# First expert layer in two sets of eight tiles, the first routed inside the attention's last batch

### What is the reference?

```python
x = x + _L0_xattn_ref(_layernorm(x), ctx_1024, ...)        # 8 batches of 256 tokens
x = x + _L0_ffn_ref(_layernorm(x), ...)
# _L0_ffn_ref:
scores = sigmoid(x_flat @ gate.T + bias)                   # 2048 x 9
top_scores, selected = top_k(scores, 2)
top_scores = top_scores / (sum(top_scores) + 1e-20)
cw = einsum('tk,tke->te', top_scores, one_hot(selected))
for e in range(9):
    h = silu(x_flat @ ew1[e].T) * (x_flat @ ew3[e].T)      # hidden size 352
    out = out + cw[:, e:e + 1] * (h @ ew2[e].T)
x = x + _L1_xattn_ref(ctx_1024, _layernorm(x), ...)
x = x + _L1_ffn_ref(x, ...)
```

### What was edited?

The 16 tiles become two sets of eight, each with its own list of at most 24 blocks, its own two scratches and its own routing, so 48 blocks are computed instead of 40. The steps of the first set's routing are spread over head steps 0 to 7 of the attention's last batch; of its 16 scatters four are issued in that batch, six in the closing step and six behind it. The second set's routing is spread over the first 14 of the blocks, with its 16 scatters beside them; its rows are loaded once block 20 is stored. The gathers of the first set are issued when its six groups of four blocks are stored, and its results are added to x at blocks 34 to 41; those of the second follow behind the last block. The running sum over tiles is no longer made on VectorE but by accumulating matmuls. Cut to its core:

```diff
-BLOCKS = 2 * NT + E0 - 1
+SET = NT // 2
+SET_BLOCKS = 2 * SET + E0 - 1
+SET_GROUPS = SET_BLOCKS // 4
+BLOCKS = 2 * SET_BLOCKS
 GROUPS = BLOCKS // 4
...
@@ SyncE @@
-            sp.wait_ge(scattered2, 32 * NT)
-            for q in range(GROUPS // 2):
-                load(xs2[:, 8 * q:8 * q + 8, :], xs_dram.rearrange("(t p) d -> p t d", p=P)[:, 8 * q:8 * q + 8], xs_in[q])
-            load(W1raw[:, 0:INNER], a["Wq"], w1_in)
...
+            def fetch_blocks(s):
+                sp.wait_ge(scattered2, 32 * SET * (s + 1))
+                for q in range(SET_GROUPS):
+                    g = SET_GROUPS * s + q
+                    load(xs2[:, 4 * g:4 * g + 4, :], xs_dram[s].rearrange("(t p) d -> p t d", p=P)[:, 4 * q:4 * q + 4], xs_in[q])
+
+            sp.wait_ge(pv_done, 2 * H0 * B)
+            fetch_blocks(0)
             for g in range(GROUPS):
                 sp.wait_ge(y2_copied, 4 * g + 4)
...
+                if g == SET_GROUPS - 2:
+                    fetch_blocks(1)
+                    load(W1raw[:, 0:INNER], a["Wq"], w1_in)
+                    load(W1raw[:, INNER:], a["Wkv"], w1_in)
+                    load(Wout, a["Wout"].rearrange("(v p) d -> p v d", p=P), w1_in)
...
@@ GpSimd @@
+            def scatter(s, first, n):
+                pool.wait_ge(places_ready, s + 1)
+                pool.wait_ge(xn_kept, B // 2 * (s + 1))
+                for m in range(first, first + n):
+                    t, k = SET * s + m // 2, m % 2
+                    pool.indirect_dma_start(xs_dram[s], bass.IndirectOffsetOnAxis(place_i[:, k * NT + t:k * NT + t + 1], 0), xn_all[:, t, :], None).then_inc(scattered2, 16)
+
+            def gather(s):
+                for r in range(3):
+                    pool.wait_ge(y2_out[r], 16 * ((SET_GROUPS * (s + 1) + 2 - r) // 3))
+                for t in range(SET * s, SET * (s + 1)):
+                    for k in range(2):
+                        pool.indirect_dma_start(yg2[s][:, k, t % SET, :], None, ys_dram[s], bass.IndirectOffsetOnAxis(place_i[:, k * NT + t:k * NT + t + 1], 0)).then_inc(gathered[t // 4], 16)
...
+                    if new and not more and h in (9, 10, 11, 13):
+                        if h == 9:
+                            pool.wait_ge(zeroed2, 16 * GROUPS)
+                        scatter(0, {9: 0, 10: 1, 11: 2, 13: 3}[h], 1)
+                    if not new and h in (3, 8):
+                        scatter(0, {3: 4, 8: 7}[h], 3)
             over_batches(pool, step)
...
+            scatter(0, 10, 2 * SET - 10)
+            scatter(1, 0, 2 * SET)
+            gather(0)
+            gather(1)
             inverse_roots(8, 8)
...
@@ VectorE: in the attention's head steps @@
+                    if not old and h == 3:
+                        number_blocks()
+                    if new and not more:
+                        if h == 1:
+                            add_bias(0)
+                        if h == 2:
+                            pick_top(0)
+                        if h == 3:
+                            pick_index(0)
+                        if h == 4:
+                            pick_experts(0)
+                        if h == 6:
+                            keep_ranks(0)
+                            count_blocks(0)
+                        if h == 7:
+                            place(0)
+                    if not new and h == 1:
+                        own_blocks(0)
...
@@ VectorE: in the loop over the blocks, i from 0 to BLOCKS + 1 @@
+                if i == 3:
+                    add_bias(1)
+                if i == 5:
+                    pick_top(1)
+                if i == 6:
+                    pick_index(1)
+                if i == 7:
+                    pick_experts(1)
+                if i == 9:
+                    keep_ranks(1)
+                if i == 10:
+                    count_blocks(1)
+                if i == 11:
+                    place(1)
+                if i == 12:
+                    own_blocks(1)
+                if i in (13, 14):
+                    share_weights(i - 13)
+                if 34 <= i < 42:
+                    combine2((i - 34) // 4, (i - 34) % 4 // 2, (i - 34) % 2 * 2, 2)
...
@@ ScalarE @@
+            def squash(s):
+                act.wait_ge(gate_biased, s + 1)
+                part = score9[:, SET * s:SET * s + SET]
+                act.activation(part, part, ACT.Sigmoid).then_inc(gate_sig, 1)
...
+                    if new and not more and h == 1:
+                        squash(0)
             over_batches(act, step)
-
-            act.wait_ge(gate_biased, 1)
-            act.activation(score9, score9, ACT.Sigmoid).then_inc(gate_sig, 1)
...
+                if i == 4:
+                    squash(1)
...
@@ TensorE @@
+            def gates(s):
+                pe.wait_ge(next_copied, (B - 1, B + 1)[s])
+                for t in range(SET):
+                    i = mm(gate_bank[s][:, t], xmT[:, (SET * s + t) * P:(SET * s + t + 1) * P], gateT, start=True, stop=True)
+                i.then_inc(gate_made, 1)
+
+            def rank(s):
+                pe.wait_ge(chosen_ready, s + 1)
+                mm(gate_bank[s], before, chosen, start=True, stop=False)
+                for d in range(1, SET + 1):
+                    i = mm(gate_bank[s][:, d:], ones[:, :], chosen[:, 0:SET + 1 - d], start=False, stop=(d == SET))
+                i.then_inc(rank2_made, 1)
...
             def turn_x(g):
-                if g % 2 == 0:
-                    pe.wait_ge(xs_in[g // 2], 16)
+                pe.wait_ge(xs_in[g % SET_GROUPS], 16 * (g // SET_GROUPS + 1))
...
+                    if i == SET_BLOCKS:
+                        pe.wait_ge(owners_ready, 2)
...
+                    if i == 3:
+                        gates(1)
+                    if i == 4:
+                        pe.wait_ge(gate_biased, 2)
+                    if i == 9:
+                        rank(1)
+                    if i == 10:
+                        pe.wait_ge(rank_read, 2)
```

More of the change, by code:

```diff
@@ L189, in build @@
         y2 = work[:, 3712:5248].rearrange("p (r n) -> p r n", r=3)
-        compared = work[:, 5248:5248 + BLOCKS * E0]
+        compared = work[:, 5248:5248 + SET_BLOCKS * E0]
         xn_all = shared[:, 0:NT * D].rearrange("p (t d) -> p t d", t=NT)
         xs2 = late[:, 0:BLOCKS * D].rearrange("p (t d) -> p t d", d=D)
-        yg2 = late[:, 0:2 * NT * D].rearrange("p (k t d) -> p k t d", k=2, d=D)
+        yg2 = [late[:, 4096 * s:4096 * s + 2 * SET * D].rearrange("p (k t d) -> p k t d", k=2, d=D) for s in range(2)]
         P1 = work[:, 0:4 * TB * KV].rearrange("p (r t k) -> p r t k", r=4, t=TB)
@@ L232, in build @@
         rstds = tiny(8).rearrange("p (r t) -> p r t", r=2)
-        block_no = tiny(BLOCKS)
-        block_rows = tiny(NT)
+        block_no, owner_f = tiny(SET_BLOCKS), tiny(SET_BLOCKS)
+        block_rows = tiny(SET)
         earlier = tiny(E0 * E0).rearrange("p (e f) -> p e f", e=E0)
-        chosen = tiny(NT * E0).rearrange("p (t e) -> p t e", e=E0)
-        prefix = tiny(2 * NT * E0).rearrange("p (r t e) -> p r t e", r=2, e=E0)
+        chosen = tiny((SET + 1) * E0).rearrange("p (t e) -> p t e", e=E0)
+        ranks = tiny((SET + 1) * E0).rearrange("p (t e) -> p t e", e=E0)
         n_blocks, first_block, past_block = tiny(E0), tiny(E0), tiny(E0)
@@ L265, in build @@
         sums = sb("sums", [P, 2, NT, E1])
-        xs_dram = nc.dram_tensor("xs_scratch", [BLOCKS * P, D], F32, kind="Internal").ap()
-        ys_dram = nc.dram_tensor("ys_scratch", [BLOCKS * P, D], F32, kind="Internal").ap()
+        xs_dram, ys_dram = ([nc.dram_tensor(f"{n}s_scratch{s}", [SET_BLOCKS * P, D], F32, kind="Internal").ap() for s in range(2)] for n in "xy")
         xe_dram = nc.dram_tensor("xe_scratch", [E1 * CAP, D], F32, kind="Internal").ap()
@@ L304, in build @@
         xn_kept, chosen_ready, rank2_made, owners_ready, places_ready = sems("xn_kept chosen_ready rank2_made owners_ready places_ready")
-        zeroed2, scattered2 = sems("zeroed2 scattered2")
-        xs_in = [sem(f"xs_in{q}") for q in range(GROUPS // 2)]
+        zeroed2, scattered2, rank_read = sems("zeroed2 scattered2 rank_read")
+        xs_in = [sem(f"xs_in{q}") for q in range(SET_GROUPS)]
         x2_turned, x2_copied, up1_made, up3_made, silu_done, h2_ready = sems("x2_turned x2_copied up1_made up3_made silu_done h2_ready")
@@ L334, in head_of @@
             return 4 * (i // 4) + 2 * (i % 2) + i // 2 % 2
+        gate_bank = [w[:, o:o + (SET + 1) * E0].rearrange("p (t e) -> p t e", e=E0) for w, o in ((FIN, 0), (PO, 2 * P))]
         SA, TU, KB, VB, OB, WB = banks[0:2], banks[2:4], banks[4], banks[5], banks[6], banks[7]
@@ L427, in _ @@
             over_batches(sp, step)
-            sp.wait_ge(scattered2, 32 * NT)
-            for q in range(GROUPS // 2):
-                load(xs2[:, 8 * q:8 * q + 8, :], xs_dram.rearrange("(t p) d -> p t d", p=P)[:, 8 * q:8 * q + 8], xs_in[q])
-            load(W1raw[:, 0:INNER], a["Wq"], w1_in)
```

(148 more changed lines are left out.)

33 lines of the change are left out of this document (2 added, 31 removed).

### Where does the old version spend its time?

One profiled execution on the slowest core, in us unless ns is written; L12 is line 12 of the kernel. 1 busy time (PEld: TensorE's weight loads), 2 busy tenths in 40 slices (PEclk: granted clock), 3 DMA queues, 4 the chain that ended last, 5 costly groups with the idle time before them and its releaser, 6 DMA issues.

```text
span 1309.5 us, 24501 instructions
## 1 busy us (share of the span) xinstructions
PE 998.8 (76%) x7224; PEld 693.1 (53%) x7224; DVE 807.0 (62%) x2516; ACT 630.6 (48%) x1468; POOL 520.4 (40%) x785
## 2 busy tenths in 40 slices
PE   1384999999994039950289999999999999994090
PEld 1262666666663027740166666666666666663080
DVE  3583999999993114424777777777777777755011
ACT  0362677767771014410366666666666666651020
POOL 3342666767762630027233333333333333321404
PEclk9586999999996569975599999999999999995595
DMA  4259555555630151011000000000000000004212
GB/s 153 86 139 317 155 154 171 173 149 163 176 90 1 40 169 34 25 41 48 1 1 1 2 1 0 0 0 0 0 0 0 0 0 1 1 1 129 61 33 62
DMA packets 85751, 84.33 MB, mean 64 GB/s; under 512 B 9090, under 2 KB 77318, under 8 KB 85184
## 3 DMA queue, kind: packets, MB, share of 16 engines
q1 hardware_dynamic: 81872, 76.07, 20.0%
q0 software_dynamic: 3824, 7.58, 2.1%
HBM read 55.48 MB, written 11.53 MB: 51 GB/s over the span
## 4 chain that ended last, share of the span: by engine, by line
PE 48%; POOL 6%; DVE 5%; issue 5%; ACT 3%; DMA 2%; POOLq 0%; DVEq 0%; ACTq 0%; SPq 0%
PE bank L1174 10%; PE bank L1394 8%; PE bank L1445 8%; PE bank L1361 5%; PE bank L1362 3%; PE bank L1363 3%; POOL late L561 2%; PE bank L1348 2%; PE bank L1454 2%; POOL xs_scratch L555 2%; PE bank L1330 2%; PE bank L1331 2%; ACT work L1124 1%; PE bank L1502 1%; PE bank L1493 1%
## 5 line engine op out<-in xcount | busy, mean ns | idle before, releaser
L573 POOL TENSOR_SCALAR work<-work,small 128x512 f32<-128x512 f32 x256 | 174.1, 692 | 357.7 <-DVE small L868 357.7
L1174 PE MATMUL bank<-const,work 128*128 128x128 f32 (+1 forms) x1224 | 174.3, 284 | 123.6 <-DVE work L621 90.3
L1174 PEld LDWEIGHTS bank<-const,work 128*128 128x128 f32 (+1 forms) x1224 | 145.6, 145 | 150.5 <-DVE work L621 87.9
L891 DVE TENSOR_REDUCE small<-bank 128x1 f32<-128x512 f32 x256 | 164.8, 686 | 87.6 <-PE bank L1394 87.6
L1124 ACT ACTIVATE work<-bank,small 128x512 f32<-128x512 f32 x256 | 174.5, 686 | 82.5 <-DVE small L891 82.5
L702 DVE CUSTOM_DVE_ANT_0 late<-bank,work 128x256 f32<-128x256 f32 x512 | 186.1, 419 | 35.4 <-DMA work<-in_mask 19.0
L514 POOL TENSOR_SCALAR late<-late,small 128x256 f32<-128x256 f32 x256 | 120.9, 483 | 103.6 <-DVE small L702 102.5
L1027 ACT ACTIVATE late<-turned 128x512 f32<-128x512 f32 x256 | 138.1, 591 | 25.1 <-PE turned L1174 23.3
L1174 PE MATMUL turned<-const,late 128*128 128x128 f32 x1024 | 144.4, 283 | 7.1 <-ACT late L1027 5.2
L1394 PE MATMUL bank<-keys,high 64*128 64x512 f32 x768 | 124.0, 428 | 5.8 <-ACT work L1124 5.0
L1174 PEld LDWEIGHTS turned<-const,late 128*128 128x128 f32 x1024 | 111.7, 143 | 28.4 <-ACT late L1027 4.8
(11 more groups left out here) (219 smaller groups left out, 1664.9 us busy)
## 6 DMA issues: line engine op xcount, KB each, us to landing
work<-in_mask SPq DMA_DIRECT2D x128, 256.0 KB, 3.8
qk<-high SPq DMA_DIRECT2D x128, 64.0 KB, 2.1
qk<-planes SPq DMA_DIRECT2D x128, 64.0 KB, 2.1
xs_scratch<-zeros SPq DMA_DIRECT2D x10, 256.0 KB, 3.0
late<-xs_scratch SPq DMA_DIRECT2D x5, 512.0 KB, 6.7
ys_scratch<-work SPq DMA_DIRECT2D x10, 256.0 KB, 2.3
ffnw<-in_W SPq DMA_DIRECT2D x2, 1024.0 KB, 7.3
ffnw<-in_W SPq DMA_DIRECT2D x8, 256.0 KB, 7.1
```

What stands on the lines that cost most here:

```text
L573: pool.tensor_scalar(P1[:, n, t, :], P1[:, n, t, :], rc1[:, n, t:t + 1], 1.0, ALU.mult, ALU.mult).then_inc(p1_ready, 1)
L891: dve.tensor_reduce(nm1[:, 2 * (p % 2) + r, t:t + 1], SA[r][:, :], X, ALU.max, negate=True).then_inc(nm1_ready, 1)
L1174: return pe.transpose(dst, src, ident)
```

### What were the times without the change?

| what | us |
|---|---|
| time, median of 3 runs (lowest to highest) | 1312.99 (1311.44 to 1314.69) |
| the profiled execution's own time | 1311.31 |
| its span | 1309.5 |
| last copy of the attention ends (ScalarE, L1043) | 411.44 |
| 16 gate products begin, end (L1302) | 411.49, 418.49 |
| first scatter issue starts (GpSimd, L555) | 431.81 |
| first product of a block starts (TensorE, L1330) | 479.97 |
| last product of a block ends (L1348) | 574.33 |
| first gather issue starts, last ends (GpSimd, L561) | 577.77, 619.46 |
| first scores of the cross attention start (L1394) | 653.37 |

### What did the forecast say?

It took the blocks as bound by TensorE, 2.29 us each. Terms of -53, -21, +18.3, +7, +7 and +3 summed to -38.7 us of 1313, giving 1274 us, range 1263 to 1288.

### Did it help?

Faster: a run takes 3.4% less time than it did.

The changed kernel takes 1267.83 us (median of 4 runs, 1267.00 to 1270.49), the kernel before beside it 1313.17 us: a ratio of 0.9659, with a 95% interval from 0.9639 to 0.9678. That is 45.3 us less.

A forecast was written before the change was run, and what follows sets the result against it.

The forecast's parts named there:

- The wait ahead of the blocks: Attention's end to first block product: 68.5 us falls to about 15 to 16 us, 53 us saved.
- The gathers: Behind the blocks only the last 16 gathers remain; 16 x 1.30 us = 21 us saved.
- The attention: Last batch: about 6 us of VectorE routing, two table changes and scatters between GpSimd's subtractions lengthen it by 7 us.
- Eight more blocks: Block stage: eight blocks more at 2.29 us each cost 18.3 us.
- The second set's work in the blocks: Second set's gate, rank, table changes and VectorE steps sit in the chain of the blocks: 7 us added.
- the wait for its rows: Among the blocks: second set's load, issued only after block 20, lands some 3 us after its first rows are wanted.
- The cross attention's normalisation: Behind the last gather: layer normalisation stays, its inverse roots still behind all gathers in GpSimd's queue; no saving.
- The way to the other side: Stalls among blocks drop TensorE's clock to 0.5; twenty blocks give back 44 us, kernel 1318 us; slower given 0.02.
- The table changes: ScalarE's function table: two changes within the attention's 7 us, others within the second set's 7 us; no separate size.

### Why was the prediction right, and which of its sizes were off?

The change makes the kernel 45 us faster (1313.2 to 1267.8 us) because two holes in which TensorE had almost nothing to do became shorter: the one ahead of the blocks went from 68.5 to 12.6 us, the gathers behind them from 41.7 to 19.9 us. Routing and scattering the first eight tiles inside the attention's last batch is worth 23.0 us: with that work put back behind the attention, and all else as changed, the kernel took 1290.9 us. Gathering the first set's results beside the second set's blocks is worth 22.0 us: with the gathers put back behind all blocks it took 1289.8 us. With both put back it took 1311.3 us, the old time within 2 us. Both placements need the split, but the split by itself earns about what it costs: in that last kernel the wait ahead of the blocks was 27.4 us shorter than before, and the block stage 28.7 us longer.

The prediction gave 1274 us, with a range of 1263 to 1288, so the time lay inside, 6 us below the forecast. Its points in turn:

- **The wait ahead of the blocks: 53 us saved.** It was 56.0 us (68.5 us down to 12.6). The mechanism was right: six scatters, one landing and one load are what is left. The size was off by about 1 us in each of three places: the issue of the last scatter was counted twice, once among the scatters and once in the 2.2 us of its landing; the load was taken at 4 us, but a piece of four blocks took 2.9 us where one of eight had taken 4.1; and the first of the six scatters starts 1.0 us ahead of the attention's end, not at it. Against that, the 1.2 to 2.2 us that the forecast left over for the turning and the copy ahead of the first product were 2.0 us.
- **The gathers: 21 us saved.** 21.7 us in the trace. The prediction's price of 1.30 us each became 1.25 us; with all 32 put back behind the blocks of the changed kernel they took 40.6 us, before 41.7 us.
- **The attention: 7 us longer.** 6.8 us by the ends, 5.9 us when the start of the kernel is left out. That the size came out right is in part luck, for the causes named for it (routing on a VectorE that is busy for 18.01 of 20 us, table changes, scatters) left out TensorE's own products. By the distance from one head step to the next, the step with the gate products is 0.9 us longer and the four from the rank products on 2.0 us together, where the rank products alone take 2.1 us on the chain of waits. So some 3 us go with TensorE's products, and VectorE's steps behind the rank add nothing that shows. The step with the sigmoid is 1.8 us longer; with a copy in the sigmoid's place that step was as before, and the whole attention 1.3 us shorter. A late step and the closing step, both behind scatters, are 1.0 us longer together; without the ten scatters they were as before, but the gate and sigmoid steps were 0.7 us longer in that execution, so the attention was only 0.4 us shorter. The share of TensorE's products is read from the traces; no kernel was run that moves them alone.
- **Eight more blocks: 18.3 us.** With 48 blocks in one set in the kernel before, the time rose by 18.2 us and the block stage by 19.5 us.
- **The second set's work in the blocks 7 us, and the wait for its rows 3 us.** Together the runs show 8.7 us of the predicted 10: 122.6 us of block stage against 113.9 us for 48 blocks in one set. The wait itself was 2.7 us. The products behind it ran slowly, as the granted clock stood at 0.79 in the 8 us around it: from the end of the wait to the last product it took 62.9 us, against 61.5 us in the kernel with the first set routed behind the attention, where the clock stayed at 1.00. That leaves about 4.6 us for the work that was put at 7; its gate and rank products take 1.9 and 2.1 us of TensorE, and with the sigmoid a copy the stage was 1.0 us shorter, which is within what this stage differs by from kernel to kernel. The reason given for the wait, a load issued only after block 20, is one of two: the store ahead of that load left its queue at 487.23 us and the last scatter landed at 487.34 us, so that either alone would have set it.
- **The cross attention's normalisation is not moved.** Last gather to first scores: 33.9 us before, 33.8 us after.
- **The way to the other side**, a clock that falls back among the blocks and costs 44 us, did not come about. The clock was 0.50 in the 11.8 us ahead of the blocks and 1.00 from 440 to 487 us; the one wait in the middle took it to 0.79 for 8 us.
- **The table changes** stood in the sum without a price of their own. Two of them in the last batch cost 1.3 us. The Trainium skill, page "ScalarE: Activation LUTs", section "What ACT_TABLE_LOAD costs", puts a switch at 2.66 us, 1.28 us of load and 1.38 us of drain. This trace agrees with the load; the sigmoid in the last batch starts 0.01 us behind it, and the load itself 0.02 us behind the activation before, which leaves no room for such a drain, so here the measurement decides.

So the two main savings came about as forecast; the causes of the longer attention were only in part the ones named, and the second set's work was put some 2 us too high. The term that was off by most is the wait ahead of the blocks, by 3.0 us. With 0.7 us on the gathers and 0.3 us on the attention and the blocks (35.3 us predicted, 35.0 measured) that is 4 of the 6 us by which the forecast was high. The rest lies between the spans of the two profiled executions, 42.8 us apart, and the medians, 45.3 us apart, with runs of the changed kernel spread over 3.5 us.

### What carries over to other kernels?

A stage that waits for a list of all its input can be cut in two even when the cut costs more padding, if the transfers between the stages are issued one after the other by an engine with room elsewhere: here eight more blocks and the second set's work cost 28 us, which shorter scatters ahead of the blocks paid for. The cut alone earned next to nothing (1311.3 us against 1313.1); only the placement of the first half's routing before, and of its gathers after, did. So price each placement by itself: count what is left behind the last dependency (six scatters, one landing, one small load), and count each item once.

### What did the runs show of the hardware?

- The scatters and gathers take as long as GpSimd takes to issue them one after the other, while the DMA engines are busy for 0.19 to 0.27 of the time where no block runs beside them. In the median it is 1.26 us from one to the next for a scatter and 1.25 us for a gather of 128 rows of 512 bytes, the same beside blocks as alone. In the kernel before, whose calls carry a bounds check, the medians were 1.28 and 1.30 us; that the check makes the difference was not tried by itself, nor were rows of another size.
- Ten such issues in GpSimd's queue between its subtractions, busy for 69% of the time before the change, lengthened the attention by 0.4 us net between two traces. The two places behind such issues, a late head step and the attention's closing step, were longer by 1.1 us (2.52 us against 1.90, and 17.09 against 16.63).
- A single wait of 2.7 us in the middle of full activity cost clock in most traces, but not in all. Six kernels have this wait at the join of the two sets. In five of them (2.70 to 2.74 us, and 3.25 us with the copy in the sigmoid's place) the granted clock in the 8 to 9 us around it was 0.67 to 0.80 and the products behind it ran slowly; from the end of the wait to the last product they took 62.8 to 64.4 us. With the first set alone routed behind the attention, a wait of 2.68 us was followed by a granted clock of 1.00, and that stretch took 61.5 us. What makes the difference was not tried. First lines of the timeline of the changed kernel, where six products take 1.49 us behind the wait, then of the kernel with the first set routed behind the attention, where they keep the 0.83 us that they had before it:

```profile
490.42 1.12 PE L1270 MATMUL bank<-const,late 128*128 128x128 f32 x4 [2.72 <-DMA late<-xs_scratch]
491.33 0.85 PE L1270 MATMUL bank<-const,work 128*128 128x128 f32 x3
491.97 1.49 PE L1468 MATMUL bank<-ffnw,work 128*128 x6
```

```profile
510.02 0.83 PE L1442 MATMUL bank<-ffnw,work 128*128 x6
...
514.72 0.66 PE L1250 MATMUL bank<-const,late 128*128 128x128 f32 x4 [2.68 <-DMA late<-xs_scratch]
515.21 0.49 PE L1250 MATMUL bank<-const,work 128*128 128x128 f32 x3
515.54 0.83 PE L1442 MATMUL bank<-ffnw,work 128*128 x6
```
